# Which partitions hold the two fields of a replicated tile, and in how many transfers it is loaded

**Profile.** One profiled execution on the slowest core, in us unless ns is written; L12 is line 12 of the kernel. 1 busy time (PEld: TensorE's weight loads), 2 busy tenths in 40 slices (PEclk: granted clock), 3 DMA queues, 4 the chain that ended last, 5 costly groups with the idle time before them and its releaser, 6 DMA issues.

```text
span 2576.3 us, 30984 instructions
## 1 busy us (share of the span) xinstructions
PE 2431.9 (94%) x7772; PEld 1449.2 (56%) x7772; DVE 2069.6 (80%) x1994; ACT 1214.4 (47%) x1426; POOL 1934.3 (75%) x1208
## 2 busy tenths in 40 slices
PE   3899999999999999999999999999999999899998
PEld 1455555655555555555555555655556556566564
DVE  3788886888868988788887988888986988878884
ACT  1254554445444555444544454454544545445452
POOL 7587786888868878787877877877886878765553
PEclk9999999999999999999999999999999999999999
DMA  7999997999979999899998999979998899979990
GB/s 202 213 206 198 209 210 166 215 201 205 206 163 214 212 208 208 182 206 209 215 215 176 207 197 207 215 174 212 210 211 195 201 197 210 201 168 214 201 206 11
DMA packets 136193, 507.19 MB, mean 197 GB/s; under 512 B 31157, under 2 KB 49053, under 8 KB 90669
## 3 DMA queue, kind: packets, MB, share of 16 engines
q1 hardware_dynamic: 115965, 499.61, 87.3%
q0 software_dynamic: 20000, 5.16, 1.9%
q10 hardware_dynamic: 16, 0.01, 0.0%
HBM read 496.85 MB, written 7.82 MB: 196 GB/s over the span
## 4 chain that ended last, share of the span: by engine, by line
POOL 28%; PE 28%; issue 22%; DMA 14%; SPq 4%; DVE 3%; ACT 1%; POOLq 0%; DVEq 0%; ACTq 0%
POOL prod_lo L469 16%; PE acc L819 14%; POOL emb L452 12%; DMA shifts<-x_dram 9%; DMA x_dram<-h 4%; PE acc L843 4%; PE acc L827 3%; PE acc L829 3%; DVE prod L601 3%; SPq L372 2%; PE spare L777 1%; ACT prod_hi L704 1%; PE spare L775 1%; SPq L388 0%; SPq L385 0%
## 5 line engine op out<-in xcount | busy, mean ns | idle before, releaser
L469 POOL TENSOR_TENSOR prod_lo<-prod,prod_hi 128x1024 fp32r<-128x1024 f32 x562 | 1332.2, 2386 | 459.6 <-ACT prod_hi L704 454.9
L601 DVE TENSOR_TENSOR prod<-x,x_rep 128x1024 f32<-128x1024 f32 x1152 | 1334.8, 1216 | 154.5 <-PE acc L843 73.1
L819 PE MATMUL acc<-prod,w_whole 128*128 128x512 f32 x2944 | 1402.1, 597 | 0.3
L704 ACT CAST prod_hi<-prod 128x1024 fp32r<-128x1024 f32 x562 | 588.8, 1048 | 764.6 <-DVE prod L601 637.0
L819 PEld LDWEIGHTS acc<-prod,w_whole 128*128 128x128 f32 x2944 | 559.2, 191 | 422.1 <-issue 349.8
L843 PE MATMUL acc<-prod_lo,w_hi 128*128 128x512 f32 x1316 | 641.2, 556 | 35.4 <-POOL prod_lo L469 35.4
L827 PE MATMUL acc<-prod_hi,w_hi 128*128 128x512 f32 x1316 | 596.8, 454 | 71.4 <-ACT prod_hi L704 71.1
L452 POOL DMA_INDIRECT emb<-table,ids_sb x585 | 558.0, 954 | 137.7 <-issue 117.2
L829 PE MATMUL acc<-prod_hi,w_lo 128*128 128x512 f32 x1316 | 522.5, 397 | 0.0
L843 PEld LDWEIGHTS acc<-prod_lo,w_hi 128*128 128x128 f32 x1316 | 246.8, 191 | 293.1 <-issue 210.4
L601 DVE TENSOR_TENSOR prod<-x,shifts 128x1024 f32<-128x1024 f32 (+1 forms) x192 | 194.9, 1043 | 229.5 <-DMA shifts<-x_dram 195.4
(11 more groups left out here) (49 smaller groups left out, 663.9 us busy)
## 6 DMA issues: line engine op xcount, KB each, us to landing
x_rep<-x_dram SPq DMA_DIRECT2D x576, 512.0 KB, 19.2
shifts<-x_dram SPq DMA_DIRECT2D x64, 1280.0 KB
x_rep<-x_dram SPq DMA_DIRECT2D x64, 384.0 KB
own_last_sb<-x_dram SPq DMA_DIRECT2D x64, 256.0 KB
shifts<-x_dram SPq DMA_DIRECT2D x64, 256.0 KB
shifts<-x_dram SPq DMA_DIRECT2D x256, 64.0 KB
own_sb<-x_dram SPq DMA_DIRECT2D x64, 256.0 KB
emb<-table,ids_sb POOLq DMA_INDIRECT x585
```

The source lines that it names most:

```text
L469: nc.gpsimd.tensor_tensor(prod_lo[:, p:p + 2, :], prod[:, p:p + 2, :], prod_hi[:, hi:hi + 2, :].bitcast(f32), ALU.subtract).then_inc(pool_ ...
L601: nc.vector.tensor_tensor(to, x.unsqueeze(1).to_broadcast([128, n, COLS]), operand, ALU.mult).then_inc(prod_ready, 1)
L704: nc.scalar.copy(prod_hi[:, hi:hi + 2, :], src).then_inc(hi_ready, 1)
L819: last = nc.tensor.matmul(z, w_whole[:, k, :], prod[:, ring + i, :], start=first and i == 0, stop=final and i == len(g.tiles) - 1)
```

**Old kernel.**

| what | value |
|---|---|
| median of 3 runs | 2580.03 us (2567.26 to 2588.22) |
| the profiled execution's own time | 2578.11 us |
| its span | 2576.3 us |
| granted TensorE clock, mean | 0.987 |
| PE busy | 2431.9 us (94%) |
| DVE busy | 2069.6 us (80%) |
| POOL busy | 1934.3 us (75%) |
| ACT busy | 1214.4 us (47%) |
| DMA queue of SyncE | 499.61 MB, 87.3% of the time of 16 DMA engines |
| whole DMA rate over the span | 197 GB/s |
| `x_rep` transfers of 512 KB | 576, median 19.2 us from issue to landing |

**Computes.**

```python
for idx, (W, b) in enumerate([(w0, b0), (w1, b1), (w2, b2)]):
    z = jnp.einsum('bhd,bkd,hks->bsd', x0, xk, W) + b[None, :, None]   # x0: 39 fields, s: 128
    z = jax.nn.relu(z)
    if idx != 2:
        xk = z[:, :64, :]          # 64 rows go on to the next layer
        direct.append(z[:, 64:, :])
    else:
        direct.append(z)
z = jnp.sum(jnp.concatenate(direct, axis=1), axis=-1)
h = jnp.maximum(jnp.concatenate([z, dense_ctx], axis=1) @ W_top1 + b_top1, 0.0)
h = jnp.maximum(h @ W_top2 + b_top2, 0.0)
y = h @ W_top3
```

**Patch.** Of a tile with two fields, the first field t now lies in partitions 0 to 31 and 96 to 127, the second, 20 + t, in partitions 32 to 95. Up to four such tiles are loaded by three transfers: 64 partitions, 32 and 32, in that order, in place of two of 64. Tile 19 is loaded by one transfer of 128 partitions; before, its lower half came with tiles 16 to 18 and its upper half by a transfer of its own. A chunk has 16 such transfers where it had 11, of the same bytes. The rows of the weights are put in the same order on the host, and VectorE waits for the new counts. Three helper functions move to an outer scope unchanged.

```diff
+INNER = slice(32, 96)
...
-                sp.dma_start(tiles_to(x0_rep, slice(0, KEPT), at, 4),
-                             fields_from(c, 4 * k, (0, KEPT), (0, 1), 4)).then_inc(loaded, 16)
+
                 n = 3 if k == 4 else 4
-                sp.dma_start(tiles_to(x0_rep, slice(KEPT, 128), at, n),
-                             fields_from(c, TILES + 4 * k, (0, KEPT), (0, 1), n)).then_inc(loaded, 16)
+                for rows, field in ((INNER, TILES), (slice(0, INNER.start), 0), (slice(INNER.stop, 128), 0)):
+                    sp.dma_start(tiles_to(x0_rep, rows, at, n),
+                                 fields_from(c, field + 4 * k, (0, rows.stop - rows.start), (0, 1), n)
+                                 ).then_inc(loaded, 16)
                 if k == 4:
-                    sp.dma_start(x0_rep[KEPT:128, at + 3, :],
-                                 fields_from(c, SHORT_K, (0, KEPT), (0, 1))).then_inc(loaded, 16)
...
+                    sp.dma_start(x0_rep[:, at + 3, :],
+                                 fields_from(c, SHORT_K, (0, 2), (0, KEPT))).then_inc(loaded, 16)
...
-                                dve.wait_ge(x0_loaded[p.chunk % 2][k], 16 * (3 if k == 4 else 2) * times)
+                                dve.wait_ge(x0_loaded[p.chunk % 2][k], 16 * (4 if k == 4 else 3) * times)
...
 def tile_weights(w, t):
     other = t if t == SHORT_K else TILES + t
-    return np.concatenate([w[f * KEPT:(f + 1) * KEPT] for f in (t, other)])
+    lower, upper = w[t * KEPT:(t + 1) * KEPT], w[other * KEPT:(other + 1) * KEPT]
+    inner = INNER.start
+    return np.concatenate([lower[:inner], upper[inner:], upper[:inner], lower[inner:]])
```

More of the change, by code:

```diff
@@ L294, in gathered_in, with fields_from, tiles_to, used @@
             return 16 * FIELDS * n if r == 1 else FIRST_ROWS + 16 * FIELDS * (n - 1)
+        def fields_from(chunk, field, outer, inner, n=1):
+            base = x0_dram[bass.ds(chunk, 1), 1 + field:2 + field, :]
+            return bass.AP(base.tensor, base.offset, [[outer[0] * COLS, outer[1]],
+                                                      [inner[0] * COLS, inner[1]], [1, n * COLS]])
+        def tiles_to(tensor, rows, at, n):
+            return tensor[rows, at:at + n, :].rearrange("p t c -> p (t c)")
+        def used(section, j, rel, tiles):
+            groups = section.find(2, rel).groups
+            return Counts(section, j).groups + max(g.n for g in groups if set(g.tiles) & set(tiles)) + 1
         block = ctx.enter_context(nc.Block())
@@ L316, in load_ids @@
                 sp.dma_start(ids_sb[:, r, :], ids[bass.ds(b * ROWS, ROWS), :]).then_inc(ids_loaded[r], 16)
[L318 to L325, removed]
             def store_x0(b):
@@ L384, in load_x0 @@
                 at, loaded = x_slot(rel, 4 * k), x0_loaded[rel % 2][k]
-                sp.dma_start(tiles_to(x0_rep, slice(0, KEPT), at, 4),
-                             fields_from(c, 4 * k, (0, KEPT), (0, 1), 4)).then_inc(loaded, 16)
                 n = 3 if k == 4 else 4
-                sp.dma_start(tiles_to(x0_rep, slice(KEPT, 128), at, n),
-                             fields_from(c, TILES + 4 * k, (0, KEPT), (0, 1), n)).then_inc(loaded, 16)
+                for rows, field in ((INNER, TILES), (slice(0, INNER.start), 0), (slice(INNER.stop, 128), 0)):
+                    sp.dma_start(tiles_to(x0_rep, rows, at, n),
+                                 fields_from(c, field + 4 * k, (0, rows.stop - rows.start), (0, 1), n)
+                                 ).then_inc(loaded, 16)
                 if k == 4:
-                    sp.dma_start(x0_rep[KEPT:128, at + 3, :],
-                                 fields_from(c, SHORT_K, (0, KEPT), (0, 1))).then_inc(loaded, 16)
-            def used(section, j, rel, tiles):
-                groups = section.find(2, rel).groups
-                return Counts(section, j).groups + max(g.n for g in groups if set(g.tiles) & set(tiles)) + 1
+                    sp.dma_start(x0_rep[:, at + 3, :],
+                                 fields_from(c, SHORT_K, (0, 2), (0, KEPT))).then_inc(loaded, 16)
             for dst, src in ((eye_sb[:], eye), (bias_sb[:, 0:1], bias0), (bias_sb[:, 1:2], bias1),
```

**Outcome.** New time over old: 1.0235, so slower.

After the change the kernel takes 2635.56 us (median of 4 runs, 2631.8 to 2636.5) against 2573.65 us before: a ratio of 1.0235, with a 95% interval of 1.0176 to 1.0294. It is slower by about 62 us, one microsecond per chunk. The profiled execution has a span of 2634.6 us against 2576.3.

The account below looks back on a forecast made before the run. TensorE was taken as busy almost throughout, with the DMA engines next. Up to 2 us off 53 waits gave VectorE 70 to 106 us; about half reaching TensorE meant 45 us less: 2535 us, range 2480 to 2585.

Parts of the forecast that it names:

- merely adds five transfers per chunk: On the DMA queue shared by x_rep and shifts: no byte or product removed, five transfers per chunk added.
- `shifts` land about 1.3 us earlier: On the shared queue: two x_rep loads, each 4.5 us instead of 5.1, stand ahead of shifts, landing it about 1.3 us earlier.
- TensorE wait 45 us less: At TensorE's waits for the rounding and low parts, 106.5 us in all: about half of VectorE's gain arrives, 45 us less.
- fall by 70 to 106: VectorE's 212.2 us of waits for shifts: up to 2 us off each of 53 waits, 70 to 106 us.
- The rival that the prediction named: In x_rep loads: a 32-partition transfer takes 2.6 us, like 64; 8 us net per chunk, 3090 us; slower by over 1% 0.11.
- The step that the new partitions load faster: In x_rep loads: four tiles (1.05 MB) take 4.5 us instead of 5.1, as partitions 32 to 95 reach all ports.
- The prediction's rates, 204 and 278 GB/s: From profile stretches: 278 GB/s with 128-partition shifts, assumed for partitions 32 to 95; 204 with 64-partition x_rep, kept for the 32s.
- the two transfers of 32 lost nothing: In x_rep loads: the two 32-partition transfers stay at the 204 GB/s rate, 2.6 us of the four tiles' 4.5.
- The share that reaches TensorE: From VectorE's waits for shifts to TensorE's waits: about half of the 70 to 106 us gets through.
- this path: x_rep shares a queue with shifts; VectorE waits for shifts; TensorE feels it through the rounding and low parts, 106.5 us.

**Why the prediction was wrong.**

The forecast was 2535 us, faster by 45 us, in a range of 2480 to 2585; measured were 2635.56 us, slower by 62 us.

**The main cause of the measured outcome** is the one transfer that now loads tile 19, the tile with one field. Its source is written as 2 times 64 rows, and the 256 KB then go over two of the 16 DMA engines. These two carry 131 KB of it each, where sixteen would carry 16 KB each, in a queue whose even share is some 490 KB per engine and chunk (7.8 MB in all). What is issued behind it and needs all 16 engines lands late: the large transfer of `shifts`, the operands of layer 0, landed a median of 20.3 us after its issue, and 10.6 us with the source written as 128 times one row. With that one line altered and all else of the change kept, the kernel took 2475.02 us, 4.3% less than before (ratio 0.9569, interval 0.9501 to 0.9637). With the two-engine transfer put alone into the kernel before, it took 2909.65 us (ratio 1.1252). The number of engines shows in the count of packets under 512 B: per chunk the change added 66, which is 15 x 16 + 2 less 11 x 16; the source of 128 rows added 14 to that, and one of 4 times 32 rows added 2, as sixteen and four engines should. It also shows in the packets in flight: exactly two of SyncE's queue, of those of 512 B and more, were in flight for 267 us after the change, 14 us before it, and 12 us with the source of 128 rows.

The Trainium skill (DMA: Bandwidth & Descriptors, "Why a DMA increments its semaphore by 16 and not by 1") says that a DMA takes the largest number of engines up to 16 that divides, on both sides, the size of the slowest dimension that is not 1. Here the destination begins with 128 partitions and the source with 2, 4 or 128, so by it two, four and sixteen engines are used, and the three packet counts agree.

**The step that failed** is that the change removes no byte and no product and merely adds five transfers per chunk, from which the prediction had `shifts` land about 1.3 us earlier and TensorE wait 45 us less. It counted bytes and transfers and took for granted that every transfer spreads over the 16 engines; tile 19's transfer was put at nothing. The runs showed that this transfer alone turns a kernel of ratio 0.9569 into one of 1.0235: VectorE's waits for `shifts` rose from 212.2 to 290.5 us where they were to fall by 70 to 106. The rival that the prediction named, that a 32-partition transfer takes as long as one of 64, was not the cause either: with all the 32-partition transfers kept and tile 19's source altered, the kernel was faster than before.

**What held.** The step that the new partitions load faster was right. With tile 19 on sixteen engines in both, they took the kernel from 2550.47 to 2475.02 us, 75 us, and the packet time of the queue from 2218 to 1834 us of 16 engines, 6.0 us per chunk. The prediction's rates, 204 and 278 GB/s, gave 0.6 us for four tiles and so 3 us per chunk. Of the 6.0 us, 4.2 are the packets of 6 and 8 KB, which load the tiles with two fields, so that term was too small; the rest is time saved by the packets of the other transfers, which the prediction left out. That the 64 partitions from 32 to 95 gained and the two transfers of 32 lost nothing, as the prediction had it, is not shown by a run: the packets do not name their partitions. It is likely, as a quarter of the packets of 8 KB took 347 ns or less where it had been 549, and the slowest quarter 587 or more where it had been 640. The share that reaches TensorE held too: between these two kernels VectorE's waits for `shifts` fell from 176.4 to 23.5 us, and the time by half of that. The Trainium skill (SBUF — State Buffer, "Door 1: The DMA port swizzle") lets partitions 0 to 63 reach only half of SBUF's DMA ports; 32 to 95 reach all by the same rule, and the shorter packet time agrees.

**The sum**, in shares of the time before: loading tile 19 whole by one transfer of sixteen engines gives -1.5% (0.9851), the new partitions and their three transfers -2.8 (0.9569), and tile 19 on two engines +6.7 (1.0235), together +2.35%. The last term holds for the new partitions; with the old ones two engines cost 14%.

**Where the lost time is seen.** The waits of VectorE for `shifts` rose from 212.2 to 290.5 us, the wait of ScalarE for `own_sb` from 50.6 to 191.2. Behind both stand the products of layer 0, then `prod_hi` and `prod_lo`. The waits of TensorE's matmuls for these two rose by 40.1 us and TensorE's busy time by 20.2, together about the 58.3 us that the span gained. The prediction followed this path in the right order but with the sign of a `shifts` that lands earlier.

**What stays open.** On two engines, the cost was 359 us with the old partitions (2550.47 to 2909.65) and, by the ratios, about 170 us with the new ones. Exactly two packets were in flight for about as long in both, 266 and 267 us. With tile 19 on sixteen engines, the queue had nothing in flight for 74 us with the old partitions and for 387 us with the new. That the old ones leave less slack in the queue is thus a likely reason, but no run separates it. Nor did a run issue tile 19's transfer behind the operands of layer 0 in place of ahead of them.

**What to carry to other kernels.**

When a DMA's access pattern is rewritten, look at its outermost count on both sides before its bytes: 2 x 64 and 128 x 1 name the same replicated rows, and here the choice was worth 6.7% of the kernel. A lower mean share of the DMA engines is no proof of relief; when a wait for a DMA grows while the share falls, set the change in the count of the smallest packets against the number of transfers, and look at how many packets are in flight at once. Here tiles loaded to partitions 32 to 95, 0 to 31 and 96 to 127 took the kernel 75 us less than tiles cut at partition 64; the rows of the weights were put in that order on the host, so the order is worth choosing for the DMA.

**What the runs showed of the hardware that was not expected.**

The mean DMA share did not tell which kernel was bound by its DMA: it was 73.4% of the span in the queue of SyncE at 2635.56 us, 75.7% in the slowest kernel (2909.65 us), 74.3% in the fastest (2475.02 us) and 87.3% in the kernel before. What told it was the time with exactly two packets of that queue in flight: 267, 266, 12 and 14 us.

The kernel before has a smaller case of the same kind, which the change left alone: in each chunk four transfers of 64 KB into `shifts` have a source whose outermost count is 4. Exactly four packets of SyncE's queue were in flight for 140 us of its span. That these transfers are the reason is likely, but no run altered them.

A late transfer also touched TensorE's clock. In one chunk of the kernel after, the granted clock was 1.00 until 1240 us, then 0.69 and, from 1242 to 1246, 0.50, which is 1.2 of 2.4 GHz, after TensorE had done nothing from 1238 to 1242. In the slowest kernel (2909.65 us), where its matmuls waited 313.1 us for `prod_hi`, the mean granted clock was 0.941 against 0.987 before, and the same matmuls kept TensorE busy for 2540.2 us against 2431.9. This may be why that kernel lay 90 us above the estimate of at most 2820 us, which counted the load on the two engines alone; no run isolated it.
